# Shared tiles multiplied in pairs with stationary weights, routing one step earlier, scatters that add

**Profiler page.** How to read it: one execution, slowest core, us unless ns; L and a number is a source line. 1 busy time by engine, 2 the same in 40 slices (tenths; PEclk the granted TensorE clock), 3 DMA queues, 4 the chain that set the end, 5 groups by cost and what they waited for, 6 DMA issues and landing times.

```text
span 1753.1 us, 35834 instructions
## 1 busy us (share of the span) xinstructions
PE 1659.0 (95%) x10891; PEld 1486.5 (85%) x10892; DVE 1078.7 (62%) x2600; ACT 814.7 (46%) x1595; POOL 616.1 (35%) x685
## 2 busy tenths in 40 slices
PE   8999999999999999777667999999999999999998
PEld 7799999999999978666556888888888888888887
DVE  6777787787777857655536444444444444444688
ACT  5556656656656544343323333333333333333553
POOL 2643534534322013344443233333333333333331
PEclk9999999999999999888878999999999999999999
DMA  3234334343345261111112313214414323111796
GB/s 121 79 127 141 113 133 127 121 134 117 126 166 192 103 217 47 52 56 62 64 64 80 105 61 102 78 54 126 126 54 125 112 86 107 55 55 55 167 258 162
DMA packets 110770, 189.83 MB, mean 108 GB/s; under 512 B 15124, under 2 KB 75156, under 8 KB 110424
## 3 DMA queue, kind: packets, MB, share of 16 engines
q1 hardware_dynamic: 81480, 125.40, 21.9%
q0 software_dynamic: 27808, 61.12, 12.3%
q10 hardware_dynamic: 1392, 2.10, 0.3%
HBM read 106.60 MB, written 81.97 MB: 108 GB/s over the span
## 4 chain that ended last, share of the span: by engine, by line
PE 53%; another core or an unknown queue 4%; DVE 4%; issue 2%; ACT 2%; DVEq 0%; ACTq 0%
PE f_bank L845 30%; PE f_bank L31 5%; PE f_bank L33 5%; PE f_bank L32 5%; PE f_bank L835 5%; PE f_bank L827 3%; DVE f_prod L888 1%; DVE f_aT_lo L882 0%; DVE f_xT_lo L877 0%; ACT w_all L1220 0%; ACT more_rows L1220 0%; ACT f_aT_hi L869 0%; DVE Z L1460 0%; ACT early_vt L1239 0%
## 5 line engine op out<-in xcount | busy, mean ns | idle before, releaser
L845 PE MATMUL f_bank<-w_all,f_xT_hi 128*128 x1080 | 350.6, 405 | 0.5 <-issue 0.2
L888 DVE TENSOR_TENSOR f_prod<-f_silu_g,f_bank 128x512 f32<-128x512 f32 x199 | 136.7, 687 | 239.7 <-PE f_bank L845 200.0
L882 DVE TENSOR_TENSOR f_aT_lo<-f_bank,f_aT_hi 128x512 fp32r<-128x512 f32 x199 | 137.3, 690 | 168.1 <-ACT f_aT_hi L869 160.2
L845 PEld LDWEIGHTS f_bank<-w_all,f_xT_hi 128*128 128x128 f32 x1080 | 192.9, 188 | 38.4 <-issue 1.9
L1269 ACT ACTIVATE more_rows<-f_bank,score 128x256 f32<-128x256 f32 x135 | 63.9, 474 | 327.7 <-PE f_bank L33 323.5
L845 PE MATMUL f_bank<-w_all,f_xT_lo 128*128 x540 | 212.8, 394 | 0.0
L1180 POOL DMA_DIRECT2D more_rows<-x_rows x135 | 74.6, 552 | 390.3 <-PE f_bank L827 363.2
L869 ACT ACTIVATE f_aT_hi<-f_bank 128x512 fp32r<-128x512 f32 x199 | 117.6, 591 | 185.0 <-PE f_bank L835 111.6
L845 PE MATMUL f_bank<-w_shared,f_xT_hi 128*128 128x512 f32 x512 | 186.9, 440 | 1.6 <-issue 1.6
L873 ACT ACTIVATE f_silu_g<-f_bank 128x512 f32<-128x512 f32 x199 | 118.7, 596 | 142.1 <-PE f_bank L845 105.1
L690 DVE TENSOR_REDUCE bmax<-s_pair 128x1 f32<-128x512 f32 (+1 forms) x192 | 166.4, 867 | 14.1 <-PE s_pair L33 10.8
(11 more groups left out here) (258 smaller groups left out, 4196.0 us busy)
## 6 DMA issues: line engine op xcount, KB each, us to landing
w_all<-w_parts SPq DMA_DIRECT2D x84, 256.0 KB
more_rows<-x_rows POOLq DMA_DIRECT2D x135, 130.0 KB
w_parts<-piece_hi SPq DMA_DIRECT2D x27, 512.0 KB, 2.6
w_parts<-piece_raw SPq DMA_DIRECT2D x27, 512.0 KB, 3.5
XS<-in_x SPq DMA_DIRECT2D x32, 256.0 KB, 3.0
XR<-in_x SPq DMA_DIRECT2D x32, 256.0 KB, 2.7
x<-XR SPq DMA_DIRECT2D x32, 256.0 KB, 4.4
Z<-x SPq DMA_DIRECT2D x4, 2048.0 KB, 11.2
```

What stands on the lines that cost most here:

```text
L845: mm = pe.matmul(out[:, 0:I], l, w, start=(c == 0 and k == 0), stop=(c == HC - 1 and k == 2))
L882: dve.tensor_tensor(flat(aT_lo, par), a_bank[:, 0:I], flat(aT_hi, par).bitcast(F32), ALU.subtract).then_inc(f.aT_lo_done, 1)
L888: dve.tensor_tensor(prod[:, par, :], silu_g[:, par, :], u_bank[:, 0:I], ALU.mult).then_inc(f.prod_done, 1)
```

**Starting point.**

| | before |
|---|---|
| median of 3 runs | 1752.4 us |
| profiled execution, its own time | 1754.72 us |
| profiled execution, span | 1753.1 us |
| TensorE matmul busy | 1659.0 us (95%) |
| VectorE busy | 1078.7 us (62%) |
| ScalarE busy | 814.7 us (46%) |
| GpSimd busy | 616.1 us (35%) |

**Task.**

```python
h = layernorm(x) * (1 + ca) + sa
x = x + ga * attention(h)                      # softmax(q k / sqrt(128)) v, w_o
h = layernorm(x) * (1 + cb) + sb
shared = (silu(h @ shared_gate.T) * (h @ shared_up.T)) @ shared_down.T
probs = sigmoid(h @ router_w.T + routing_bias)
scores, indices = top_k(probs, 2)              # scores divided by their sum
combined = sum over the two experts e of a token: score_e * expert_e(h)
x = x + gb * (shared + combined)
```

**Modification.** Shared tiles are taken in pairs: step k computes half of the 512 inner columns for two tiles at once, with a 128 x 128 piece of the weights stationary and 256 token columns streaming, 24 matmuls instead of 12. The product then comes out with inner columns on partitions, so its high and low parts are cut straight from it, without turning, and the down products of a pair follow on the odd steps. The up product alternates between two banks. Rows are normalised, turned and split one step further ahead, the router's small matmuls of step n+1 stand inside step n, and the choosing is spread over four steps for every group, while the ranks of a group are counted at the end of a step whose preceding step held the second choice. Ten single tiles instead of eight come before the experts (42 steps), 22 after. The scatters of the experts' results add to one row for each token, in memory that SyncE fills with zeros in 16 pieces; the last stretch loads one copy and no adding DMA, in an order by `chunk_order`, and the late tiles' results are added into the loaded slots.

```diff
     xT_hi, xT_lo = sb("xT_hi", [P, 3, HC, 2, P], F32R), sb("xT_lo", [P, 3, HC, 2, P], F32R)
...
+    def pe_pair_gate_up(pe, m, k, weights, up_free, value, beside=iter(())):
+        pe.wait_ge(f.xT_lo_done, m - k % 2 + 2)
+        if m >= 1:
+            pe.wait_ge(f.silu_done, m)
+        flat = lambda t, c: t[:, k // 2 % 2, c, :, :].rearrange("p t n -> p (t n)")
+        for out, hi, lo, done in ((g_bank, *weights[0], f.gate_mm), (up_home(k), *weights[1], f.up_mm)):
+            if done is f.up_mm and value > 0:
+                pe.wait_ge(up_free, value)
+            for i in range(HALF_IC):
+                o = P * (HALF_IC * (k % 2) + i)
+                for c in range(HC):
+                    x_hi, x_lo = flat(xT_hi, c), flat(xT_lo, c)
+                    w_hi, w_lo = hi(c)[:, o:o + P], lo(c)[:, o:o + P]
+                    for n, (w, x) in enumerate(((w_hi, x_hi), (w_hi, x_lo), (w_lo, x_hi))):
+                        mm = pe.matmul(out[:, 2 * P * i:2 * P * i + 2 * P], w, x, start=(c == 0 and n == 0),
+                                       stop=(c == HC - 1 and n == 2))
...
+    def pe_pair_down(pe, m, k, third, weights, parts=(0, 1)):
+        hi, lo = weights[2]
+        for half in parts:
+            at = third(k - k % 2 + half)
+            for i in range(HALF_IC):
+                c = HALF_IC * half + i
+                o = 2 * P * i + P * (k % 2)
+                mm = product(pe, f.y_bank[m % 2][:, 0:H], aT_hi[:, at, o:o + P], aT_lo[:, at, o:o + P],
+                             hi(c), lo(c), c == 0, c == IC - 1)
...
+    def act_pair_products_high(act, m, at):
+        act.wait_ge(f.prod_done, m + 1)
+        act.activation(aT_hi[:, at, :], prod[:], ACT.Copy).then_inc(f.aT_hi_done, 1)
...
+            for k in range(ZEROS):
+                sp.dma_start(y_v[:, NT // ZEROS * k:NT // ZEROS * (k + 1), :],
+                             d.pad[:, 0:H].unsqueeze(1).to_broadcast([P, NT // ZEROS, H])).then_inc(zeroed, 16)
+                sp.wait_ge(zeroed, 16 * k + 16)
...
                 pool.indirect_dma_start(d.y_rows, bass.IndirectOffsetOnAxis(ap=goes_to[:, par, :], axis=0),
-                                        y[:, par, :], None).then_inc(y_sent[par], 16)
+                                        y[:, par, :], None, compute_op=ALU.add).then_inc(y_sent[par], 16)
...
-            for k in range(CHUNKS):
-                pool.wait_ge(y_in[k % SLOTS], 16 * (k // SLOTS + 1))
-                pool.dma_start(slots[:, k % SLOTS], y_v[1, :, C * k:C * k + C, :], accum_op=ALU.add
-                               ).then_inc(y_sum[k % SLOTS], 16)
...
             for n in range(ALL):
-                if n >= 2:
-                    down(n - 2, n % 2, shared_weights)
-                if n >= 1:
-                    f.pe_turn_products(pe, n - 1, (n - 1) % 2)
-                if n + 1 < ALL:
-                    turn(n + 1)
-                else:
+                if n + 2 < ALL:
+                    turn(n + 2)
+                elif n + 1 == ALL:
                     turn_block(0, 0)
-                if 1 <= n < STEPS and n % GS == 0:
-                    pe.wait_ge(logit_done, n // GS)
-                f.pe_gate_up(pe, n, n % 2, shared_weights, router(n) if n < STEPS else iter(()))
-                if n < STEPS and n % GS == 1 and 0 < n // GS <= CLOSE:
-                    ranks(n // GS - 1)
-                if n % GS == 0 and n // GS > CLOSE and n <= STEPS:
+                if n % 2 and n >= 3:
+                    down_pair(n - 3)
+                if n + 1 < STEPS:
+                    pe.wait_ge(f.xT_lo_done, n + 2)
+                    if n and (n + 1) % GS == 0:
+                        pe.wait_ge(logit_done, (n + 1) // GS)
+                smalls = chain(router(0), router(1)) if n == 0 else router(n + 1) if n + 1 < STEPS else iter(())
+                f.pe_pair_gate_up(pe, n, n, shared_weights, f.prod_done, n - 1, smalls)
+                if n % GS == 1 and 1 <= n // GS <= GROUPS:
                     ranks(n // GS - 1)
...
             def routing(n):
-                g, i = n // GS - 1, n % GS
-                if 0 <= g < CLOSE:
+                g, i = (n - GS + 1) // GS, (n - GS + 1) % GS
+                if 0 <= g < GROUPS:
                     (choose_first, choose_second, scores, place)[i](g)
-                elif CLOSE <= g < GROUPS and i == 0:
-                    choose_first(g)
-                    choose_second(g)
-                    scores(g)
-                elif CLOSE <= g < GROUPS and i == 1:
-                    place(g)
...
-    d.extra = 8
+    d.extra = 10
...
-    d.y_rows = nc.dram_tensor("y_rows", (TOP * T + P, H), F32, kind="Internal").ap()
+    d.y_rows = nc.dram_tensor("y_rows", (T + P, H), F32, kind="Internal").ap()
```

More of the change, by code:

```diff
@@ L7 @@
 from contextlib import ExitStack
+from itertools import chain
 import numpy as np
@@ L818, in gated_blocks, with pair_rows, both_rows, block_rows @@
     f.y_mm, f.y_out = sem("y_mm"), sem("y_out")
-    flat = lambda t, par: t[:, par, :, :].rearrange("p c t -> p (c t)")
-    f.part = part = lambda t, m, par: t[:, par, 0:f.columns_at(m), :].rearrange("p c t -> p (c t)")
-    def pe_turn_rows(pe, m, par, rows, ready, value):
+    of_rows = lambda columns: x_bank[:, 0:P * columns].rearrange("p (c t) -> p c t", t=P)
+    def pair_rows(t, k):
+        return t[:, k // 2 % 2, :, k % 2, :]
+    def both_rows(t, k):
+        first = k // 2 % 2
+        return t[:, first:3:2 - first, :, k % 2, :]
+    def block_rows(t, par):
+        return t[:, 2, :, par, :]
+    def up_home(k):
+        return (u_bank, a_bank)[k % 2]
+    def pe_turn_rows(pe, m, columns, rows, ready, value, free=None, taken=0):
         pe.wait_ge(ready, value)
-        if inside(m - 1, count):
+        if free is not None:
+            pe.wait_ge(free, taken)
+        elif inside(m - 1, count):
             pe.wait_ge(f.xT_lo_done, m)
-        for c in range(f.columns_at(m)):
+        for c in range(columns):
             mm = pe.transpose(x_bank[:, P * c:P * c + P], rows(c), d.ident[:])
         mm.then_inc(f.xT_mm, 1)
-    def pe_turn_products(pe, m, par):
+    def pe_turn_products(pe, m, j, par):
         pe.wait_ge(f.prod_done, m + 1)
@@ L842, in pe_gate_up @@
             for c in range(HC):
[L843 to L851, removed]
@@ L853, in pe_down @@
-    def pe_down(pe, m, par, weights, free=None, value=0):
+                mm = product(pe, out[:, 0:I], xT_hi[:, 2, c, par, :], xT_lo[:, 2, c, par, :], hi(c), lo(c),
+                             c == 0, c == HC - 1)
+            mm.then_inc(done, 1)
+    def pe_pair_gate_up(pe, m, k, weights, up_free, value, beside=iter(())):
[14 more added lines that the diff above has]
+                                       stop=(c == HC - 1 and n == 2))
+                        if i == HALF_IC - 1 and c == HC - 1 and n == 2:
+                            mm.then_inc(done, 1)
+                        small = next(beside, None)
+                        if small:
+                            small()
@@ L854, in pe_down @@
+    def pe_down(pe, m, par, weights, free, value):
         pe.wait_ge(f.aT_lo_done, m + 1)
-        if free is not None:
-            pe.wait_ge(free, value)
+        pe.wait_ge(free, value)
         hi, lo = weights[2]
         for c in range(IC):
-            mm = product(pe, f.y_bank[par][:, 0:H], aT_hi[:, par, c, :], aT_lo[:, par, c, :], hi(c), lo(c),
-                         c == 0, c == IC - 1)
+            mm = product(pe, f.y_bank[par][:, 0:H], aT_hi[:, par, P * c:P * c + P], aT_lo[:, par, P * c:P * c + P],
+                         hi(c), lo(c), c == 0, c == IC - 1)
@@ L863, in act_rows_high, with act_both_high @@
+    def act_both_high(act, m, k):
+        act.wait_ge(f.xT_mm, m + 1)
+        act.activation(both_rows(xT_hi, k), x_bank[:, 0:2 * HC * P].rearrange("p (s c t) -> p s c t", s=2, c=HC),
+                       ACT.Copy).then_inc(f.xT_hi_done, 1)
     def act_rows_high(act, m, par):
         act.wait_ge(f.xT_mm, m + 1)
[L865 to L869, removed]
@@ L968, in ffn_phase @@
     CHUNKS = NT // C
+    ZEROS = 16
     SLOTS = 8
+    chunk_order, chunks_of = [], []
+    resting = iter(range(ALL // C))
+    for i in range(LATE):
+        chunks_of.append([])
+        goal = (CHUNKS - 2) * max(0, i - 2) // (LATE - 3)
+        if i >= 4 and i % 2 == 0:
+            chunks_of[i].append((ALL + i - 4) // C)
+        while len(chunk_order) + len(chunks_of[i]) < goal:
+            chunks_of[i].append(next(resting))
+        first = len(chunk_order)
+        chunk_order += chunks_of[i]
+        chunks_of[i] = list(range(first, len(chunk_order)))
+    chunk_order += [CHUNKS - 1, CHUNKS - 2]
+    assert sorted(chunk_order) == list(range(CHUNKS))
     PIECE = I
@@ L976, in ffn_phase @@
         sem = lambda n: ctx.enter_context(nc.semaphore(n))
[L977 to L978 removed]
+        f = gated_blocks(ctx, nc, d, "f", L0 + LATE, H, I)
         x_bank, l_bank, r_bank = f.bank[3], f.bank[6], f.bank[7]
@@ L1042, in ffn_phase @@
```

(153 more changed lines are left out.)

200 lines of the change are left out of this document (119 added, 81 removed).

**Forecast.** TensorE's work per tile and a stall in every group of four steps were taken to set the time; 60 us less in the first stretch and 19 in the late one gave 1752 - 79, about 1673 us, range 1646 to 1712.

**After the run.** Slower: a run takes 0.71% more time than it did.

The changed kernel took 1764.4 us (median of 11 runs) against 1752.1 us for the kernel before: a ratio of 1.0071, 95% interval 1.0051 to 1.0092. It is 12 us slower, where 79 us less were forecast.

A forecast was written before the change was run, and what follows sets the result against it.

The forecast's parts named there:

- the stall put down to the ranks: First stretch: about 13.7 us of each group is ranks waiting for their own step's second choice; one step's distance removes most.
- The term for turning: Shared tiles: turning a tile's product takes TensorE 0.44 us, and this goes away for all 64 tiles.
- The first stretch as a sum: First stretch: 177 us steps, 44 single tiles, 16 ranks, 23 remaining stalls; 260 us against 320, 60 less.
- nearly full: First stretch: VectorE nearly full, one reason given for the 23 us left for stalls that stay.
- The blocks should not move: Experts' stretch: the experts' blocks were to keep their time, with no change counted.
- The strongest way to the other side: Experts: adding scatters' cycle grows to 5.6 us against 4.85 steps; 135 blocks give back 100 us, total 1774; slower at 0.04.
- The late stretch: Shared tiles after the experts: from 24 tiles at 4.87 us to 22 at 4.43, 19 us less.

**Why the prediction was wrong.**

**The main cause.** The change did most of what it was to do, but not where the time was lost. In the first stretch, where the first 40 tiles (42 after the change) go through the shared expert, each group of four steps loses 11 to 13 us because TensorE almost comes to a stand while GpSimd gives out the group's 16 scatters in a row. With one scatter left of 16, the kernel before took 1661.9 us instead of 1752 and the changed one 1673.2 instead of 1764: the stall cost 90 and 95 us of the first stretch, before and after alike. On top, the experts' stretch became 20 us longer, 18 of them because the scatters of the experts' results now add: with plain ones in their place it took 654.9 us instead of 673.0, and the changed kernel 1740.8 us, 0.9927 of the kernel before.

**The step that failed: the stall put down to the ranks.** The prediction read 13.7 us of waiting in each group off two neighbouring steps and two neighbouring groups. That was about right: with one scatter left a group took 11 us less. It then took the cause from the code: the ranks (TensorE's count of how many rows go to each expert) wait for the second choice of their own step, and one step of distance would take most of that away. The runs showed otherwise. In the kernel before with its scatters cut to one, the ranks stood in the same place, waited 4.9 us in all of the stretch, and a group took 25.6 us. In the changed kernel the ranks wait for nothing, and a group still takes 35 to 38 us. The rows that could have told it stood in the trace of the kernel before: the gap before the ranks ended in "issue" in one group (7.66 us), that is, in no wait that the view names, and GpSimd's scatters ran from 785.8 to 806 us, right across it. A wait that one step's order explains in the code has to be held against every engine that is at work in that time.

**The term for turning.** 0.44 us for each tile was sized well: without the stall a group went from 25.6 to 23.6 us, 0.5 for each step, with the rest of the change in it. But it bought little: over steps 8 to 28 a group took 36.8 us in both kernels, so the stall took 13.2 us of a group after the change and 11.2 before it. Only the last groups came out shorter (35.7 us over steps 16 to 28, against 38.5 before). Why the stall grew is not shown. The new gate and up matmuls are twice as many and half as long, and if what slows down under the scatters is each matmul and not each column, more of them cost more; no run varied their number alone.

**The first stretch as a sum.** Forecast were 260 us for 42 tiles with 23 us of stalls left in it. Without the scatters it took 235 us, so the pieces were right; with them 329.9. The 320 us that the 260 were set against were misread: the gate product at 956.01 us, taken for the experts' first, is a shared tile's, the third before the experts, as its weights say (start, length, what):

```profile
955.66 1.17 PE L845 MATMUL f_bank<-w_shared,f_xT_hi 128*128 128x512 f32 x2
...
970.74 0.71 PE L845 MATMUL f_bank<-w_all,f_xT_hi 128*128 x2
```

From product to product the stretch took 337.3 us before. So 60 us less were forecast and 7.4 measured, and 53 of the missed 91 us lie here; 20 lie in the experts, 8 in the late stretch, 10 in the two ends. VectorE, which the sum called nearly full, was busy for 57% of the stretch before.

**The experts.** "The blocks should not move" was wrong. The strongest way to the other side, scatters that take longer because they add, did come about, at a fifth of its size (20 us where 100 were priced); that its total of 1774 us lies near the measured 1764 is chance, since the stall in the first stretch made most of the difference. An adding scatter is given out in 1.60 us instead of 1.01 and lands 3.8 us after issue instead of 2.5, and GpSimd waits for each before the next. The chain of waits of the changed kernel shows the cycle (start, length, what):

```profile
1132.94 3.88 DMA y_rows<-more_rows,goes_to
...
1137.72 3.69 DMA y_rows<-more_rows,goes_to
...
1142.62 3.82 DMA y_rows<-more_rows,goes_to
```

It comes round every 4.8 to 4.9 us, the same as a block on TensorE (4.87 us before). So 91 of 134 blocks kept their time, below 4.9 us, and the others lost some: the mean rose from 4.87 to 5.02 us, where 5.6 had been priced.

**The late stretch.** 19 us less were forecast, 11.5 measured. A pair of tiles took 9.08 us at first (1661.28 to 1670.36), or 4.5 for each, where 4.43 were forecast, but 10.48 in four pairs further on. There the chain goes through VectorE (start, length, what):

```profile
1712.36 0.69 DVE f_prod L956
1713.05 0.61 DVE w_all L1758
1713.76 0.69 DVE Z L1765
1714.45 0.61 DVE w_all L1758
...
1715.77 0.42 DVE w_all L1773
1716.18 0.61 DVE f_aT_lo L948
1716.84 0.39 PE f_bank L32
```

Between a product and its low part stand the gating and adding of output chunks (L1758, L1765) and the late sum (L1773); the down matmul (L32) waits for the low part. That this order is what costs the 1.4 us of a pair is read from the chain; no run took it away. The 6 us of a later first product and the 4 us of a longer end, both left out of the forecast, were not looked into either.

**What stays open.** Why TensorE stands while the scatters are given out is not shown. The theory that the runs started from, that its instructions come late, does not fit the trace. In the group from 852 us on, the signals by which TensorE tells that a product is ready fell behind first: 0.3 us late at 855.63 us, 13.5 us late for a matmul that ended at 861.48 by its record. The matmuls that had started in between went from 2 to 11 to 30 and stayed there, and from then on starts came slowly. That looks like a queue of started matmuls that runs full because they finish slowly. Whether the matmuls themselves or only their signals were slow cannot be told, since the ends of matmuls in the profile are modelled. The Trainium skill, Runtime: NRT & Kernel Launch, section "Instruction fetch mechanics", says that each engine's sequencer fetches its instructions in blocks over a DMA queue of its own, and that the cost of crossing a block is "mostly hidden". The trace agrees here: a block of TensorE's instructions that came inside the run of scatters took 1.27 us, and blocks came at the same count of matmuls and loads with all scatters and with one.

**What to carry to other kernels.**

When an idle stretch comes back once in a group, list what every engine does in it before blaming the dependency that stands next to it in the code: taking away the other engine's work (here the scatters) costs one run and decides. When a count of started instructions looks steady before a gap, ask of the signals behind them whether a stock ran empty or a queue ran full. A long run of indirect DMAs from GpSimd beside TensorE's stream of small matmuls wanted pauses in this kernel: two bursts of 8 instead of one of 16 gave 43 us. Before a scatter is made to add, its cycle (issue, landing, and the wait for the one before) should be set against the step that it has to fit in.

**What was not expected of the hardware.**

- TensorE stalled behind scatters of 16-byte rows as it did behind those of 1040: 1777.4 us, with 80 matmuls to the first gap. 55 GB/s were moved between 636 and 956 us with the short rows, 108 with the long ones.
- While GpSimd gave out 16 scatters in a row, TensorE's signals that a product was ready came up to 13.5 us after the matmul's recorded end in the group from 852 us on; with one scatter left none came more than 0.02 us late.
- The gaps cost clock as well. Between 636 and 956 us the mean granted clock was 0.83 in the changed kernel, 0.90 with the scatters in two bursts and 0.98 with one scatter left; sixteen matmuls behind a gap took 3.61 us in the chain of waits at a granted clock of 0.50 (1.2 GHz), where sixteen others took 1.99 us at 1.00 (2.4 GHz).
- A scatter of 128 rows of 1 KB that adds cost 0.6 us more of GpSimd and landed 1.3 us later than a plain one.
